# Attention weights in PSUM, row scatters moved between stages, and a two-deep gate stage in a four-layer graph network

### What does this kernel compute?

```python
# layer 1, heads of 64 (layer 2: heads of 32, and the softmax over all edges)
mod_k  = K[src] + 0.2 * rel_w[edge_relations][:, None, :]
scores = einsum('ehd,ehd->eh', Q[dst], mod_k) / D ** 0.5
ex     = exp(scores - segment_max(scores, dst)[dst])
agg    = segment_sum((ex / denom[dst])[:, :, None] * V[src], dst)
# end of layer 3
hb = tanh(agg + bias)
i, f, g, o = split(hb @ W_ih.T, 4)
c1 = sigmoid(i) * tanh(g)
h1 = sigmoid(o) * tanh(c1)
x  = x + h1
```

### What does the change do?

The exponentials are written to PSUM instead of SBUF. The weighted values and the rescaled running sum go into a tile of their own, and one reduction over five rows takes the place of two halvings and an addition; the ring place is freed once the values are multiplied. In the first attend stage two groups of five rows are scattered in each of 12 turns where it was one; the update stage has 34 groups where it had 40, the project stage 17 where it had 23. The gate stage is unrolled, its buffers are double (the result's triple), its sigmoids are computed with Tanh, and the scaling and the bias are applied block by block.

```diff
-UPDATE_GROUPS, PROJECT_GROUPS = 40, 23
+UPDATE_GROUPS, PROJECT_GROUPS = 34, 17
+TURN_GROUPS = 2
...
-        wgt = ph.sb("wgt", [P, 2, ROWS, heads])
+        terms = ph.sb("terms", [P, ROWS, D])
+        psW = [ph.ps(f"psW{i}", [P, 512]) for i in range(2)]
+        wgt = [ps[:, 0:ROWS * heads].rearrange("p (r h) -> p r h", h=heads) for ps in psW]
...
+                        for g in range(TURN_GROUPS):
+                            hold(sp, scattered.stored[g], t * (16 * HERE))
+                            scattered.load_group(sp, g, t * TURN_GROUPS + g)
...
+                            for i in range(TURN_GROUPS * HERE * q // AQ, TURN_GROUPS * HERE * (q + 1) // AQ):
+                                if i % HERE == 0:
+                                    hold(pool, scattered.loaded[i // HERE], (t + 1) * 48)
+                                scattered.one(pool, i // HERE, i % HERE)
...
+                def weigh(w, at):
+                    vals = ring[at][:, :, D:D2].rearrange("p s (h d) -> p s h d", h=heads)
+                    return dve.tensor_tensor(terms[:, 0:QE, :].rearrange("p s (h d) -> p s h d", h=heads), vals,
+                                             bc(w[:, 0:QE, :], 3, [P, QE, heads, hd]), ALU.mult)
+                def decay(w, acc):
+                    return dve.tensor_tensor(terms[:, QE, :].rearrange("p (h d) -> p h d", h=heads), acc.rearrange("p (h d) -> p h d", h=heads),
+                                             bc(w[:, QE, :], 2, [P, heads, hd]), ALU.mult)
+                def add_up(acc):
+                    return dve.tensor_reduce(acc, terms[:, :, :].rearrange("p r d -> p d r"), AX.X, ALU.add)
...
-                        weighted = step.put(dve.tensor_tensor(vals, vals, bc(w[:, 0:QE, :], 3, [P, QE, heads, hd]), ALU.mult))
+                        weighted = step.put(weigh(w, at))
+                        decayed = step.put(decay(w, acc))
...
+                        step.until(weighted)
+                        dve.nop().then_inc(s_done[at], 1)
...
-                        halved = step.put(dve.tensor_tensor(v[:, 0:2, :], v[:, 0:2, :], v[:, 2:4, :], ALU.add))
...
-                        step.put(dve.tensor_tensor(acc_h, acc_h, bc(w[:, QE, :], 2, [P, heads, hd]), ALU.mult))
+                        step.put(add_up(acc))
...
-                        summed = step.put(dve.tensor_tensor(v[:, 0, :], v[:, 0, :], v[:, 1, :], ALU.add))
...
-                        step(dve.tensor_tensor(acc, acc, v[:, 0, :], ALU.add))
-                        dve.nop().then_inc(s_done[at], 1)
...
-                    act.activation(gi[:, :], psA[:, 0:D], ACT.Sigmoid)
-                    act.activation(gc[:, :], psA[:, D:D2], ACT.Tanh)
-                    act.activation(go[:, :], psB[:, 0:D], ACT.Sigmoid).then_inc(s_g, 1)
+                    act.activation(io[:, b % 2, :], psA[b % 2][:, :], ACT.Tanh, scale=0.5)
+                    act.activation(gc[:, b % 2, :], psB[b % 2][:, 0:D], ACT.Tanh).then_inc(s_g, 1)
...
-                step(dve.tensor_tensor(acc, acc, bc(rl[:, :], 2, [P, NB, D]), ALU.mult))
-                step(dve.tensor_tensor(acc, acc, bc(bias[:, :], 1, [P, NB, D]), ALU.add))
+                def mix(b):
+                    acc = S["big"][:, b, D:D2]
+                    dve.scalar_tensor_tensor(acc, acc, rl[:, b:b + 1], bias[:, :], ALU.mult, ALU.add).then_inc(s_n, 1)
+                def products(b):
+                    dve.wait_ge(s_g, b + 1)
+                    dve.scalar_tensor_tensor(gc[:, b % 2, :], io[:, b % 2, 0:D], 1.0, gc[:, b % 2, :], ALU.add, ALU.mult).then_inc(s_c, 1)
+                def result(b):
+                    dve.wait_ge(s_t, b + 1)
+                    step(dve.scalar_tensor_tensor(cell[:, b % 2, :], io[:, b % 2, D:D2], 1.0, cell[:, b % 2, :], ALU.add, ALU.mult))
+                    if b >= RES:
+                        dve.wait_ge(s_out[b % RES], 16 * (b // RES))
+                    dve.scalar_tensor_tensor(res[:, b % RES, :], cell[:, b % 2, :], 0.5, S["X"][:, b, :], ALU.mult, ALU.add).then_inc(s_res, 1)
```

More of the change, by code:

```diff
@@ L1538, in attend @@
         AHEAD, TURNED = 4, 2
-        scattered = RowScatter(ph, S, A, 10 + UPDATE_GROUPS, ROW_TURNS, 1) if layer == 1 else None
+        scattered = RowScatter(ph, S, A, 10 + UPDATE_GROUPS, ROW_TURNS * TURN_GROUPS, TURN_GROUPS) if layer == 1 else None
         away = ph.sb("away", [P, 4, QE, ED if layer == 1 else 1])
@@ L1554, in attend @@
         turns = lambda eng: eng.value_load(S[f"turns{layer - 1}"][0:1, 0:1], min_val=TURNS_MIN, max_val=NG_PAD // AQ)
-        CH = 12 * AQ
+        CH = 10 * AQ
         FEAT_INC = 1 if layer == 1 else 16
@@ L1575, in _ @@
                     with nc.Fori(0, ROW_TURNS, engines=[sp.engine], hint_back_edge=True) as t:
-                        hold(sp, scattered.stored[0], t * (16 * HERE))
-                        scattered.load_group(sp, 0, t)
+                        for g in range(TURN_GROUPS):
+                            hold(sp, scattered.stored[g], t * (16 * HERE))
+                            scattered.load_group(sp, g, t * TURN_GROUPS + g)
                         for q in range(AQ):
@@ L1657, in _ @@
                         act.wait_ge(s_cat, t * AQ + (k + 1))
-                        act.activation(wgt[:, k % 2, :, :], cat[:, k % 2, :, :], ACT.Exp).then_inc(s_exp, 1)
+                        act.activation(wgt[k % 2], cat[:, k % 2, :, :], ACT.Exp).then_inc(s_exp, 1)
             @block.tensor
@@ L1698, in block_of @@
                     return dve.value_load(rec[0:1, k, BLOCK:BLOCK + 1], min_val=0, max_val=NB - 1)
+                def weigh(w, at):
[7 more added lines that the diff above has]
+                    return dve.tensor_reduce(acc, terms[:, :, :].rearrange("p r d -> p d r"), AX.X, ALU.add)
                 def last_values(step, t, k, at, b):
                     dve.wait_ge(s_exp, t * AQ + (k + 1))
-                    w = wgt[:, at % 2, :, :]
-                    v = ring[at][:, :, D:D2]
+                    w = wgt[at % 2]
                     acc = blk(S["big"], b)[:, D:D2]
-                    acc_h = acc.rearrange("p (h d) -> p h d", h=heads)
                     l = blk(S["l"], b)[:, 0:heads]
-                    vals = v.rearrange("p s (h d) -> p s h d", h=heads)
                     dve.nop(nofuse=True)
                     dve.tensor_tensor(l, l, w[:, QE, :], ALU.mult)
-                    dve.tensor_tensor(vals, vals, bc(w[:, 0:QE, :], 3, [P, QE, heads, hd]), ALU.mult)
+                    step.put(weigh(w, at))
+                    step.put(decay(w, acc))
                     step(dve.tensor_reduce(tot[:, :], w[:, 0:QE, :].rearrange("p r h -> p h r"), AX.X, ALU.add))
-                    step(dve.tensor_tensor(v[:, 0:2, :], v[:, 0:2, :], v[:, 2:4, :], ALU.add))
-                    dve.tensor_tensor(acc_h, acc_h, bc(w[:, QE, :], 2, [P, heads, hd]), ALU.mult)
                     dve.tensor_tensor(l, l, tot[:, :], ALU.add)
-                    step(dve.tensor_tensor(v[:, 0, :], v[:, 0, :], v[:, 1, :], ALU.add))
-                    step(dve.tensor_tensor(acc, acc, v[:, 0, :], ALU.add))
+                    dve.nop(nofuse=True)
+                    step(add_up(acc))
                     dve.nop().then_inc(s_done[at], 1)
@@ L1725, in _ @@
                 pre(dve.memset(ring[RING - 1][:, :, D:D2], 0.0))
-                pre(dve.memset(wgt[:, 1, 0:QE, :], 0.0))
-                pre(dve.memset(wgt[:, 1, QE, :], 1.0))
+                pre(dve.memset(wgt[1][:, 0:QE, :], 0.0))
+                pre(dve.memset(wgt[1][:, QE, :], 1.0))
                 if layer == 1:
@@ L1743, in _ @@
                         score, m = cat[:, k % 2, :, :], blk(S["m"], b)[:, 0:heads]
-                        w, v = wgt[:, at % 2, :, :], ring[at][:, :, D:D2]
+                        w = wgt[at % 2]
                         acc, l = blk(S["big"], b_prev)[:, D:D2], blk(S["l"], b_prev)[:, 0:heads]
-                        acc_h, vals = acc.rearrange("p (h d) -> p h d", h=heads), v.rearrange("p s (h d) -> p s h d", h=heads)
                         dve.wait_ge(s_x, t * AQ + (k + 1))
@@ L1756, in _ @@
                                                             prod[:, :, :].rearrange("p s (h d) -> p (s h) d", d=hd), AX.X, ALU.add))
+                        step.until(weighted)
+                        dve.nop().then_inc(s_done[at], 1)
                         b_next = block_of(k + 1, t) if k < AQ - 1 else None
                         step.put(dve.tensor_reduce(tot[:, :], w[:, 0:QE, :].rearrange("p r h -> p h r"), AX.X, ALU.add))
-                        step.until(weighted)
-                        halved = step.put(dve.tensor_tensor(v[:, 0:2, :], v[:, 0:2, :], v[:, 2:4, :], ALU.add))
+                        step.until(decayed)
                         step.until(scored)
                         masked = step.put(dve.tensor_tensor(score[:, 0:QE, :], score[:, 0:QE, :], bc(mask, 2, [P, QE, heads]), ALU.add))
```

(117 more changed lines are left out.)

### What does the profiler show before the change?

The page is one execution under the profiler, slowest core; times in us unless marked ns, Lnnn a source line. Parts: engine busy times, 40 slices in busy tenths (PEclk is TensorE's granted clock), DMA queues, the critical chain, the costliest instruction groups (busy, mean ns, idle before and its releaser), DMA issues. The chain is left out here.

```text
span 4649.8 us, 53302 instructions
## 1 busy us (share of the span) xinstructions
PE 2756.2 (59%) x11454; PEld 1454.5 (31%) x11454; DVE 3256.9 (70%) x7577; ACT 752.7 (16%) x2170; POOL 3241.7 (70%) x2929
## 2 busy tenths in 40 slices
PE   4235778887775997666657575877877741000016
PEld 4135322222222885222223243444433420000003
DVE  7497368888885333888889864788888885656552
ACT  0010100000000332233223221111111111000006
POOL 0586767777775776777777576777777736777742
PEclk8555899999997998777777787788788865555559
DMA  3234356666565333655566532656666624444430
GB/s 151 45 97 153 86 142 170 169 169 167 167 167 130 60 61 72 161 158 163 159 164 168 142 72 64 171 166 166 167 165 168 168 73 96 106 105 105 105 68 26
DMA packets 408926, 594.48 MB, mean 128 GB/s; under 512 B 267146, under 2 KB 273430, under 8 KB 407806
## 3 DMA queue, kind: packets, MB, share of 16 engines
q0 software_dynamic: 185552, 519.27, 40.9%
q1 hardware_dynamic: 223278, 74.01, 6.8%
HBM read 532.97 MB, written 59.26 MB: 127 GB/s over the span
## 5 line engine op out<-in xcount | busy, mean ns | idle before, releaser
L1105 POOL DMA_INDIRECT edge_ring<-tab,edge_rec x480 | 532.6, 1110 | 146.2 <-issue 139.2
L1687 PE MATMUL edge_psX<-state,ident 128*128 128x512 f32 x720 | 480.9, 804 | 203.9 <-DMA state<-tab,edge_feat 126.3
L2012 POOL DMA_INDIRECT state<-tab,edge_rec x480 | 470.7, 981 | 154.9 <-issue 145.9
L1682 PE MATMUL edge_psX<-edge_w_edge,edge_featT 64*128 64x256 f32 x1920 | 449.7, 459 | 120.0 <-DVE edge_prod L1749 117.4
L1612 POOL DMA_INDIRECT state<-tab,edge_rec x360 | 419.8, 1166 | 129.3 <-issue 108.6
L1612 POOL DMA_INDIRECT state<-tab,edge_feat x360 | 393.4, 1093 | 109.7 <-issue 100.8
L1682 PEld LDWEIGHTS edge_psX<-edge_w_edge,edge_featT 64*128 64x128 f32 x1920 | 302.5, 222 | 414.5 <-issue 347.4
L1134 PE MATMUL edge_psX<-state,ident 128*128 x720 | 390.8, 655 | 13.1 <-DVE edge_ring L1162 12.5
L2185 PE MATMUL gate_psW<-ident,gate_w_nat 128*128 128x128 f32 x12 | 2.8, 426 | 647.3 <-DMA gate_w_nat<-in_L_gnn_W_ih 647.3
L1162 DVE TENSOR_TENSOR edge_ring<-edge_psX,edge_ring 128x1024 f32<-128x1024 f32 x240 | 293.9, 1224 | 97.2 <-PE edge_psX L1141 59.9
L1167 DVE SCALAR_TENSOR_TENSOR state<-edge_ring,state 128x512 f32 x480 | 332.8, 693 | 30.8 <-DVE edge_ring L1162 18.5
(11 more groups left out here) (444 smaller groups left out, 6270.3 us busy)
## 6 DMA issues: line engine op xcount, KB each, us to landing
sorted_d<-state SPq DMA_DIRECT2D x7, 2380.0 KB
state<-src_rows SPq DMA_DIRECT2D x25, 562.5 KB
state<-low_rows SPq DMA_DIRECT2D x25, 562.5 KB
state<-tab,edge_rec POOLq DMA_INDIRECT x840, 3.5
edge_ring<-tab,edge_rec POOLq DMA_INDIRECT x600, 3.7
update_row_out<-in_edge_attr SPq DMA_DIRECT2D x40, 156.2 KB
edge_rec<-rec_d SPq DMA_DIRECT2D x364, 8.0 KB, 2.9
state<-tab,edge_feat POOLq DMA_INDIRECT x360, 3.7
```

The lines of the kernel that those rows point to most:

```text
L1105: pool.indirect_dma_start(out=ring[:, k, s, :], out_offset=None, in_=S["tab0"][:, :], in_offset=bass.IndirectOffsetOnAxis(ap=rec[:, k, R_S ...
L1682: pe.matmul(psX[k % 2][:, s % 2, s // 2, :], featT[lo:lo + ED, k % 4, s // PAIR, :], w_edge[lo:lo + ED, :], start=(s < 2), stop=False, ski ...
L1687: last = pe.matmul(psX[k % 2][:, a, :, :], S["ident"][:, :], ring[k % RING].rearrange("p (c a) f -> p a c f", a=2)[:, a, :, 0:D], start=Fa ...
L2012: pool.indirect_dma_start(out=ring[:, k, s, :], out_offset=None, in_=S["tab3"][:, :], in_offset=bass.IndirectOffsetOnAxis(ap=rec[:, k, R_S ...
```

### What were the times without the change?

| | us |
|---|---|
| median of three runs | 4652.59 |
| the profiled execution: its own time | 4651.66 |
| its span | 4649.8 |
| PE busy | 2756.2 |
| DVE busy | 3256.9 |
| ACT busy | 752.7 |
| POOL busy | 3241.7 |
| gate stage: first weight load issued at | 4494.7 |
| gate stage: first block's ACTIVATE (L2147) starts at | 4520.23 |

### What happened to the run time?

The kernel now needs 1.6% more time.

The changed kernel takes 4714.37 us (median of ten, 4709.51 to 4733.29) where the kernel before takes 4637.54 us (median of ten on the same chips): ratio 1.0164, 95% interval 1.0143 to 1.0184. It is slower by 1.6%. The forecast was 4455 us, with a range of 4400 to 4530 us, and the measured time lies outside it.

A forecast was written before the change was run, and what follows sets the result against it. The prediction took POOL to bound the second attend and project stage, PE the update stage and TensorE the changed gate loop. Savings of 95 + 10 + 35 + 12 + 48 = 200 us gave 4455 us, range 4400 to 4530.

The forecast's parts named there:

- POOL's gathers set the second attend, with VectorE close behind: Second attend: POOL's gathers set the pace; a step falls from 7.3 to 6.4-6.5 us, saving about 95 us.
- With the weights in PSUM POOL's gathers get shorter: Attends: a gather takes about 1.0 us, against 1.87 us where it begins inside the weighting that reads two SBUF tiles.
- The reduction of 1280 elements takes 1.5 us where three additions took as much, so its cycle stays near 6.1 us: Attends: the new reduction costs VectorE no more than the additions, leaving its cycle below POOL's step of 6.4-6.5 us.
- If the strided reduction takes twice the time per element: Slower case: reduction 2.8 us, VectorE's 7.5 us cycle sets both attends, total about 4700 us; chance of slower 0.02.
- 42 x 1.28 = 54 against 37 x 1.48 = 55 us: First attend: POOL's issues per turn, after against before; 60 extra scatters cost nothing or some 10 us is gained.
- the gain of 10 us: First attend: the saving entered in the sum, from shorter POOL issues despite 60 extra scatters.
- Fewer scatters in the project and update stages: Project: 30 fewer scatters, 44 us of POOL, about 35 gained; update, where PE is always busy: 30 fewer, about 12 us.
- Two-deep gate stage: Gate stage: two 6.8 us passes leave the start, blocks fall from about 4.75 us to TensorE's time; about 48 us.

### Why was the prediction wrong?

The changed kernel was forecast to take 4455 us (4400 to 4530) and took 4714 us, 1.0164 times the time before (1.0143 to 1.0184). The main cause is one instruction of VectorE: the new reduction over five rows takes 2.33 us, because it reads with a step of 1024 bytes, where 1.5 us had been put in. With three additions (1.52 us) in its place and all else as changed, the kernel took 4586.9 us, 0.9884 times the kernel before. A second cause lies in where the extra scatters stand in a turn of the first attend, worth about 1.4% alone. Without both the kernel took 4511.42 us, 0.9689 times the kernel before on that chip.

- **POOL's gathers set the second attend, with VectorE close behind: right for the kernel before.** There 82.0 of the 90.2 us that POOL idled ahead of its gathers (2900 to 3600 us) were its own issue time. In the changed kernel it is VectorE that sets it.
- **With the weights in PSUM POOL's gathers get shorter: right, and by more than forecast.** About 1.0 us was forecast, 0.945 measured, against 1.09 before. With the weights alone put back into SBUF the gathers took 1.097 us again. The Trainium skill, "SBUF — State Buffer", section "Who interferes with whom", says that a VectorE instruction with two SBUF inputs contends with a GpSimd instruction that reads SBUF. These two numbers agree, if issuing a gather counts as such an instruction. The same section says that `tensor_tensor` was not seen to stall DMA; here it did lengthen the issue of gathers, 1.097 against 0.945 us.
- **"The reduction of 1280 elements takes 1.5 us where three additions took as much, so its cycle stays near 6.1 us": the step that failed.** 1.5 us is what it would take at the rate of the reduction that reads its elements side by side (1024 elements in 1.21 us). The new one reads each sum's five elements 1024 bytes apart. VectorE's cycle became 7.1 us, it took over as the limit, and the second attend lost 29 us instead of gaining 95. With the three additions in its place it was 83 us shorter than before (904.5 against 987.5 us). With the five elements of each sum laid side by side the reduction took 1.478 us, so the size was right for that shape; but the products that write this layout grew by 0.97 us, and that kernel took 4711.21 us. The trace of before held a warning. Its small maxima over five rows, which read with steps of 16 and 32 bytes, take 33 ns more for 20 elements more, 1.65 ns an element, where the large reduction takes under 1.2. Groups of the kernel before, from 1950 and from 2900 us:

```profile
L1766 DVE TENSOR_REDUCE m<-edge_cat 128x20 f32 x73 | 12.9, 177 | 0.0
...
L1766 DVE TENSOR_REDUCE m<-edge_cat 128x40 f32 x96 | 20.1, 210 | 0.0
```

- **The way to a slower time was named.** "If the strided reduction takes twice the time per element" was the mechanism, with 4700 us (twice the 1.5 us would be 3.0 us and a cycle of 7.6 us, where 2.8 and 7.5 were written). The chance given to a slower kernel, 2%, was far too small for a price that no row of that shape stood behind. The reduction took 1.55 times the 1.5 us and not twice, and VectorE's cycle became 7.1 and not 7.5 us, so that the time came out near 4700 is in part luck: the second cause made up for the rest.
- **In the first attend POOL's 42 issues a turn take no longer than its 37 did, "42 x 1.28 = 54 against 37 x 1.48 = 55 us": right in the count, but it missed a wait.** The issues were counted, and their place in the turn was not. The scatters had ended with two of a turn's eight steps still to come; now they end with the turn, and the next turn's records are queued behind a load that waits for them. POOL stood still 8 us at each turn. With only the same ten scatters moved to the first five steps of a turn, the first attend was 58 us shorter and the kernel took 4668.07 us, ratio 1.0027 instead of 1.0164.
- **The two causes hide each other in the first attend.** There, taking the reduction away brought 20 us while the turns' wait was still there, and 47 us (953.2 to 905.8) once it was gone. The reduction as a whole is worth 2.8% of the time before with the wait (1.0164 to 0.9884) and 3.4% without (1.0027 to 0.9689). With neither, the first attend still takes 905.8 us where it took 873.8. That is not POOL's own time: its gathers, scatters and issues add up to 792.5 us, against 792.7 before, so the shorter gathers do pay for the 60 moved scatters, as forecast. Of the 32 us, 17 lie behind POOL's last gather, where VectorE has six steps left instead of three, and 15 ahead of it, where POOL waits for records 36.3 us instead of 21.6. So the gain of 10 us does not come even then.
- **Fewer scatters in the project and update stages: right in kind, 23 us where 35 were forecast, and 5 to 9 us (over the changed kernel and its variants) where 12 were.** In the changed kernel VectorE's instruction that makes the project stage's rows no longer waits for the store of earlier rows (46.0 us before) but only for TensorE (43.8 us, 22.1 before), which is where the rest of the 44 us of removed scatters stayed.
- **Two-deep gate stage: right, 59.5 us where 48 were forecast.** Most blocks take 3.13 us (TensorE's first products start at 4659.86, 4662.99 and 4666.12) against 4.75, somewhat less than the 3.4 us of TensorE that were added up, since its groups of products overlap.

### What carries over to other kernels?

Price a reduction by its read step as well as by its element count: before three additions become one instruction, find a row with the same step, and where there is none give the doubt a real chance. When one engine is made faster, the neighbour close behind it becomes the limit, so the saving comes only if the neighbour's cycle does not grow. When work is moved into a loop, look at what the last of it holds up at the loop's edge: a load that waits for it holds everything behind it in its queue.

### What did the runs show of the hardware?

- A VectorE reduction of 1280 fp32 elements takes 1.49 us when it reads SBUF with a step of 4 or 8 bytes, 2.40 at 16 and 2.31 at 1024 bytes. The edge between 8 and 16 bytes agrees with the Trainium skill, "SBUF — State Buffer", section "Door 1: The DMA port swizzle (why `[64,N]` ≈ `[32,N]`)", which tells of 16-byte cachelines that need at least two hits each to run at full bandwidth.
- Sums of five cost the same as sums of 25: 1.49 and 1.48 us with a step of 4 bytes, 2.31 and 2.28 with 1024.
- Writing with a step of 20 bytes took a two-input product of 1024 elements from 1.215 to 1.988 us. A one-input product took 1.07 us when it read and 1.08 when it wrote with that step, against 0.69 contiguous. So the price of a step depends on the instruction too; why the two-input product pays so much more was not tried.
- A gather issued by POOL takes 0.945 us in the mean where VectorE's weighting has one operand in PSUM, and 1.1 us where both operands are in SBUF.
